# Score rows laid out as (d, copy), a new order of the second stage's round, and values stored by place in a group of 16

**Profiler page.** How to read it: one execution, slowest core, us unless ns; L and a number is a source line. 1 busy time by engine, 2 the same in 40 slices (tenths; PEclk the granted TensorE clock), 3 DMA queues, 4 the chain that set the end, 5 groups by cost and what they waited for, 6 DMA issues and landing times.

```text
span 570.1 us, 16742 instructions
## 1 busy us (share of the span) xinstructions
PE 521.4 (91%) x4700; PEld 334.7 (59%) x4700; DVE 421.2 (74%) x1116; ACT 359.2 (63%) x786; POOL 388.0 (68%) x852
## 2 busy tenths in 40 slices
PE   3999997617999999999999999999999999999995
PEld 2555454304666666666666666666666666666663
DVE  6789995424777887787777878777777887787852
ACT  1667675304766676776666767776666777766662
POOL 1667785603777777777777777777777777777763
PEclk9999998756999999999999999999999999999999
DMA  7599899993979898989797988989798989893211
GB/s 225 174 257 297 291 249 233 206 169 58 132 112 135 119 144 111 140 115 147 122 147 112 127 126 114 138 106 140 117 144 111 141 106 144 138 148 67 60 32 37
DMA packets 144898, 81.09 MB, mean 142 GB/s; under 512 B 101818, under 2 KB 130272, under 8 KB 144864
## 3 DMA queue, kind: packets, MB, share of 16 engines
q1 hardware_dynamic: 144864, 80.69, 86.1%
HBM read 56.12 MB, written 23.76 MB: 140 GB/s over the span
## 4 chain that ended last, share of the span: by engine, by line
PE 66%; issue 10%; ACT 8%; POOL 5%; DMA 4%; SPq 4%; DVE 2%; ACTq 0%; POOLq 0%; DVEq 0%
PE qbank L588 13%; PE pvbank L521 11%; PE qbank L570 8%; PE bank L485 8%; PE pvbank L529 7%; PE bank L504 7%; PE bank L510 4%; ACT onT L679 4%; PE qbank L415 3%; PE qbank L556 3%; POOL qp L834 2%; DMA qin<-q_scratch 2%; ACT pm L647 2%; POOL rs L825 1%; SPq L316 1%
## 5 line engine op out<-in xcount | busy, mean ns | idle before, releaser
L771 DVE TENSOR_REDUCE mx<-bank 128x3 f32<-128x432 f32 (+1 forms) x384 | 199.6, 547 | 54.9 <-PE bank L485 54.5
L647 ACT ACTIVATE pm<-bank 128x512 f32<-128x512 f32 x256 | 153.6, 600 | 25.4 <-PE bank L504 19.5
L485 PE MATMUL bank<-kg,qs 113*128 113x144 bf16 x1024 | 121.8, 231 | 6.3 <-DVE mx L771 3.5
L485 PEld LDWEIGHTS bank<-kg,qs 113*128 113x128 bf16 x1024 | 79.6, 99 | 44.8 <-issue 25.2
L663 ACT COPY x2T<-qbank 128x256 f32<-128x256 f32 x64 | 23.8, 372 | 111.8 <-PE qbank L556 111.8
L504 PE MATMUL bank<-qs,kg 116*128 116x256 bf16 x512 | 78.3, 274 | 13.9 <-DMA qs<-mt 13.8
L778 DVE STREAM_TRANSPOSE ot<-pvbank 128x512 f32<-128x512 f32 x64 | 45.9, 717 | 45.8 <-PE pvbank L529 45.8
L588 PE MATMUL qbank<-wf,onT 128*128 128x256 f32 x256 | 72.4, 405 | 7.6 <-ACT onT L679 1.9
L861 POOL TENSOR_TENSOR mp<-mx,zero 128x16 bf16<-128x16 f32 x64 | 14.1, 220 | 89.7 <-DVE mx L771 89.7
L521 PE MATMUL pvbank<-pm,vm 128*32 128x256 f32 x1024 | 69.3, 389 | 1.4 <-issue 1.4
L570 PE MATMUL qbank<-wcen,x2T 128*128 128x256 f32 x256 | 69.3, 393 | 0.9 <-ACT x2T L663 0.9
(11 more groups left out here) (76 smaller groups left out, 798.7 us busy)
## 6 DMA issues: line engine op xcount, KB each, us to landing
qin<-q_scratch SPq DMA_DIRECT2D x96, 256.0 KB, 6.2
q_scratch<-qp SPq DMA_DIRECT2D x16, 768.0 KB
vm<-v_scratch SPq DMA_DIRECT2D x64, 144.0 KB, 4.4
xt<-in_x SPq DMA_DIRECT2D x16, 512.0 KB, 5.1
xr<-in_x SPq DMA_DIRECT2D x32, 256.0 KB, 6.3
out_y<-ob SPq DMA_DIRECT2D x32, 256.0 KB, 3.6
kt<-k_scratch SPq DMA_DIRECT2D x96, 24.0 KB
k_scratch<-kp SPq DMA_DIRECT2D x16, 96.0 KB
```

What stands on the lines that cost most here:

```text
L485: mm = pe.matmul(tile[:, (i - first) * GWIN:(i - first + 1) * GWIN], qs[0:KMASK, u % RING, g, 8 * hp:8 * hp + 8].rearrange("k h q -> k (h ...
L647: act.activation(pm[:, par, 2 * j:2 * j + 2].rearrange("p g c -> p (g c)"), tile[:, :], ACT.Exp, scale=SCALE).then_inc(s_ex, 1)
L771: dve.tensor_reduce(mx[:, u % 2, first:past], sbank[j % 2][:, 0:(past - first) * GWIN].rearrange("p (k c) -> p k c", c=GWIN), AX.X, ALU.ma ...
```

**Old kernel.**

| what | before |
|---|---|
| time, median of 3 | 572.37 us |
| time of the profiled execution | 571.9 us |
| its span | 570.1 us |
| TensorE busy | 521.4 us (91%) |
| VectorE busy | 421.2 us (74%) |
| ScalarE busy | 359.2 us (63%) |
| GpSimd busy | 388.0 us (68%) |
| DMA packets | 144898, of which 101818 under 512 B |
| TensorE busy, 300 to 375 us | 73.62 of 75.00 us |

**Computes.**

```
def attn(x):                                  # LN(x) comes in
    q = (x @ Wq.T).reshape(b, t, 16, 16)
    k = x @ Wk.T                              # one key head of 16
    v = x @ Wv.T
    logits = einsum('btnh,bsh->bnts', q, k) * 16 ** -0.5
    mask = abs(pos[:, None] - pos[None, :]) <= 64
    probs = softmax(where(mask, logits, -1e30))
    return einsum('bnts,bsh->btnh', probs, v).reshape(b, t, 256) @ Wf.T + bf
def ffn(h):
    return h @ W.T + b + h @ (up_aux @ (lora_up @ (lora_down @ down_aux))).T
x = x + attn(layernorm(x))
x = x + ffn(layernorm(x))
```

**Patch.** Three things change. The 96 score rows are laid out as (d, copy): a copy's 16 rows are every sixth partition instead of 16 neighbours, in the loads of queries and of keys. The second stage's round has a new order on TensorE, ScalarE and VectorE, and the output projection writes another part of PSUM (wfbank). The values in DRAM lie by their place in a group of 16, so a tile is stored with four DMAs, and each partition of a block's values is loaded as one run. The first loads of queries and keys at the end of the first stage are spread over other steps.

```diff
@@ -28,6 +28,7 @@
 KWIN = P + 2 * WINDOW
 UNITS = 2 * GROUPS
 LP = SEQ + 2 * WINDOW
+LPC = LP // GQ
 
 KB = BPS + 2
 KT = (TJ + 2) * P
@@ -87,7 +88,7 @@
           edge_row, query_rows, key_rows, rest_rows, own_group, mean_rows, ident, ident_b, out):
     q_scr = nc.dram_tensor("q_scratch", (TILES, P, PARTS * FC, TILE), BF16, kind="Internal").ap()
     k_scr = nc.dram_tensor("k_scratch", (KV, BATCH * KB, PARTS, P), BF16, kind="Internal").ap()
-    v_scr = nc.dram_tensor("v_scratch", (BATCH * LP, VW), F32, kind="Internal").ap()
+    v_scr = nc.dram_tensor("v_scratch", (GQ, BATCH * LPC, VW), F32, kind="Internal").ap()
 
     ctx = ExitStack()
     with ctx:
@@ -168,6 +169,7 @@
         qbank = ctx.enter_context(nc.psum_tensor("qbank", [P, FC, 512], F32))
         pvbank = ctx.enter_context(nc.psum_tensor("pvbank", [P, 2, 512], F32))
         wbank = pvbank[:, 0]
+        wfbank = pvbank[:, 0, 256:512]
         sbank, tbank, trbank, dbank = bank[0:2], bank[2:4], qbank[:, 0], qbank[:, 1]
 
         s_early = sem("s_early")
@@ -278,8 +280,10 @@
                     sp.dma_start(k_scr[0:HD].rearrange("r (b l) a t -> r b l (a t)", b=BATCH)[:, :, at],
                                  zero[0:HD].bitcast(BF16)).then_inc(s_halo, 16)
                 for at in (0, WINDOW + SEQ):
-                    sp.dma_start(v_scr.rearrange("(b l) c -> l b c", b=BATCH)[at:at + WINDOW],
-                                 zero[0:WINDOW, 0:BATCH * VW]).then_inc(s_halo, 16)
+                    chunks = slice(at // GQ, (at + WINDOW) // GQ)
+                    for b in range(BATCH):
+                        sp.dma_start(v_scr.rearrange("r (b l) c -> r b l c", b=BATCH)[:, b, chunks],
+                                     zero[0:GQ, 0:WINDOW // GQ * VW]).then_inc(s_halo, 16)
 
             def p1(s, u):
                 ld, pj, vt, sv = s + 4, s, s - 1, (u - 1) % SLOTS
@@ -296,14 +300,15 @@
                                  kp[:, u].rearrange("p a t -> p (a t)")).then_inc(s_stq[u], 16)
                 if there(vt, TILES):
                     wait(sp, s_vn, vt + 1)
-                    at = vt * TILE + (vt * TILE // SEQ) * (LP - SEQ) + WINDOW
-                    sp.dma_start(v_scr[bass.ds(at, TILE), :].rearrange("(j p) c -> p j c", p=P),
-                                 vn[:, sv]).then_inc(s_stv[sv], 16)
-
-
-
-            Q_ROWS = ((0, 0), (HD, 0), (2 * HD, 0), (3 * HD, 1), (4 * HD, 1), (5 * HD, 2))
-            K_ROWS = ((0, 0), (HD, 1), (2 * HD, 2), (3 * HD, 1), (4 * HD, 2), (5 * HD, 2))
+                    at = vt * (TILE // GQ) + (vt * TILE // SEQ) * (LPC - SEQ // GQ) + WINDOW // GQ
+                    for j in range(TJ):
+                        sp.dma_start(v_scr[:, bass.ds(at + j * GROUPS, GROUPS), :].rearrange("r l c -> l r c"),
+                                     vn[:, sv, j]).then_inc(s_stv[sv], 16)
+
+
+
+            Q_PART = (0, 0, 0, 1, 1, 2)
+            K_PART = (0, 1, 2, 1, 2, 2)
 
             def q_load(t, par, first, past):
 
@@ -312,9 +317,10 @@
 
                         wait(sp, s_qs, BPT * (t - 1))
                         wait(sp, s_qin, 16 * Q_DMAS * t)
-                    for row, part in Q_ROWS[first:past]:
+                    for copy in range(first, past):
+                        part = Q_PART[copy]
                         sp.dma_start(
-                            qin[row:row + HD, par].rearrange("d (h c) t -> d h (c t)", c=FC).bitcast(BF16),
+                            qin[copy:KROWS:Q_DMAS, par].rearrange("d (h c) t -> d h (c t)", c=FC).bitcast(BF16),
                             q_scr[bass.ds(t, 1), :, part * FC:(part + 1) * FC].rearrange(
                                 "o (d h) c t -> d (o h) (c t)", d=HD)).then_inc(s_qin, 16)
 
@@ -324,8 +330,8 @@
                     at = key_block(t * BPT)
 
                     wait(sp, s_kc, BPT * (t - 1) + 1)
-                    for row, part in K_ROWS:
-                        sp.dma_start(kt[row:row + HD, par].bitcast(BF16).rearrange("d (j t) -> d j t", t=P),
+                    for copy, part in enumerate(K_PART):
+                        sp.dma_start(kt[copy:KROWS:Q_DMAS, par].bitcast(BF16).rearrange("d (j t) -> d j t", t=P),
                                      k_scr[0:HD, bass.ds(at, TJ + 2), part]).then_inc(s_k, 16)
                     sp.dma_start(kt[KROWS:KEDGE, par].bitcast(BF16), edge_row[:, bass.ds(at * P, KT)]
                                  ).then_inc(s_k, 16)
@@ -341,10 +347,10 @@
                 if there(vb, BLOCKS):
                     sl = (u - 1) % RING
                     wait(sp, s_pv, 2 * (vb - 3))
-                    at = vb * P + (vb // BPS) * (LP - SEQ)
-                    row = v_scr[bass.ds(at, P), :]
+                    at = vb * GROUPS + (vb // BPS) * (LPC - SEQ // GQ)
+                    row = v_scr[0, bass.ds(at, GROUPS), :]
                     sp.dma_start(vm[:, sl], bass.AP(row.tensor, row.offset, [
-                        [VW, P], [GQ * VW, GROUPS + 1], [1, VW]])).then_inc(s_v[sl], 16)
+                        [VW, GROUPS], [BATCH * LPC * VW, GQ], [1, (GROUPS + 1) * VW]])).then_inc(s_v[sl], 16)
                 if u % 2 == 0 and there(xb_, BLOCKS):
                     wait(sp, s_x2, xb_ - XRING + 2)
                     sp.dma_start(xr[:, u % XRING:u % XRING + 2], x[bass.ds(xb_ * P, 2 * P), :].rearrange(
@@ -370,14 +376,17 @@
             def first_tiles(s):
 
                 if s == 10:
-                    sp.wait_ge(s_halo, 16 * 4)
+                    sp.wait_ge(s_halo, 16 * (2 + 2 * BATCH))
                     for i in range(3):
                         sp.wait_ge(s_stq[i], 16 * S_DMAS)
-                t = (s - 10) // 3
-                if 10 <= s < 16:
-                    q_load(t, t, (s - 10) % 3 * 2, (s - 10) % 3 * 2 + 2)
-                if s in (12, 14):
-                    k_load(t, t)
+                if s in (10, 11):
+                    q_load(0, 0, s - 10, s - 9)
+                elif s in (12, 13):
+                    q_load(0, 0, 2 * (s - 11), 2 * (s - 10))
+                elif s in (14, 15):
+                    q_load(1, 1, 2 * (s - 14), 2 * (s - 13))
+                if s == 13:
+                    k_load(0, 0)
 
             for s in range(-2, TILES):
                 p1(s, s % SLOTS)
@@ -388,8 +397,10 @@
                         sp.dma_start(dst, src).then_inc(s_mask, 16)
                 first_tiles(s)
             loads(0, 0)
+            q_load(1, 1, 4, Q_DMAS)
             for i in range(2):
-                sp.wait_ge(s_stv[i], 16)
+                sp.wait_ge(s_stv[i], 16 * TJ)
+            k_load(1, 1)
             loads(1, 1)
             p1(TILES, 0)
             sp.wait_ge(s_mask, 16 * len(masks))
@@ -397,7 +408,7 @@
             step(3, 3)
             for i in range(SLOTS):
                 sp.wait_ge(s_stq[i], 16 * S_DMAS * TILES // SLOTS)
-                sp.wait_ge(s_stv[i], 16 * TILES // SLOTS)
+                sp.wait_ge(s_stv[i], 16 * TJ * TILES // SLOTS)
             p2_loop(sp, step, 4, BLOCKS + 6)
             for par in range(2):
                 sp.wait_ge(s_out[par], 16 * BLOCKS // 4)
@@ -515,6 +526,9 @@
                 wait(pe, s_v[u % RING], 16 * (n // RING + 1))
                 for a in range(2):
                     wait(pe, s_ot, n)
+                    if a == 0:
+
+                        wait(pe, s_x2, n)
                     wait(pe, s_ex, STU * n + 2 * (a + 1))
                     for k in range(HG):
                         g = HG * a + k
@@ -566,12 +580,10 @@
                                  idb[:]).then_inc(s_mtp, 1)
                 if there(e, BLOCKS):
                     wait(pe, s_x2T, e + 1)
+                    wait(pe, s_yl, e)
                     for k in range(FC):
                         mm = pe.matmul(dbank[:, 0:WIDTH], x2T[:, k], wcen[:, k], start=(k == 0), stop=(k == FC - 1))
                     mm.then_inc(s_ffn, 1)
-                s(2)
-                st(2)
-                st(3)
                 if there(b, BLOCKS):
                     wait(pe, s_on, b + 1)
                     wait(pe, s_mt, seen(b + 3))
@@ -579,14 +591,18 @@
                     for k in range(FC):
                         mm = pe.transpose(trbank[:, k * P:(k + 1) * P], on[:, k], idf[:])
                     mm.then_inc(s_ntp, 1)
+                s(2)
+                st(2)
+                st(3)
                 s(3)
-                s(4)
                 if there(b, BLOCKS):
                     wait(pe, s_onT, b + 1)
-                    wait(pe, s_yl, b)
+                    wait(pe, s_x2, b)
                     for k in range(FC):
-                        mm = pe.matmul(dbank[:, 0:WIDTH], onT[:, k], wf[:, k], start=(k == 0), stop=(k == FC - 1))
+                        mm = pe.matmul(wfbank, onT[:, k], wf[:, k], start=(k == 0),
+                                       stop=(k == FC - 1))
                     mm.then_inc(s_wf, 1)
+                s(4)
                 s(5)
                 st(4)
 
@@ -667,23 +683,23 @@
```

(25 more changed lines are left out.)

**Estimate beforehand.** The prediction took TensorE's second-stage rounds, closed serially through ScalarE's late query copy, as the bound: net 1.1 us times 62 rounds is 68 us. Sum: 572 + 68 - 5 at the hand-over = 635 us, range 612 to 658.

**Effect.** The kernel now needs 15.7% more time.

| | before | after |
|---|---|---|
| time, median of the runs | 572.37 us | 662.12 us (660.64 to 664.05) |
| ratio to before, 95% interval | | 1.157 (1.152 to 1.162) |
| span of the profiled execution | 570.1 us | 659.4 us |
| weight load of the first times_v starts | 135.1 us | 145.1 us |
| from the first to the last of the 64 times_v | 422.8 us | 502.3 us |

The lower three rows split the difference of the spans, 89.3 us: the rounds of the second stage take 79.5 us more, the way to the first of them 10.0 us, the end 0.2 us less. times_v is the step that multiplies the attention by the values; its weight loads open each round of TensorE, and the rounds are read from their starts. Most are 6.64 us before and 7.90 or 7.91 us after.

A forecast was written before the change was run, and what follows sets the result against it.

The forecast's parts named there:

- The serial tail: Second-stage round's end: last matmuls, exp, copy and release become serial, 1.93 us where it was 0.29, adding 1.64 a round.
- What the new order gives back: Second-stage rounds: earlier onT removes the output projection's wait, 0.28 us each; rest matmuls' wait for the exp shrinks, 0.25.
- Four value stores a tile cost issue time, not path: Value stores, four a tile: they take issue time but do not lengthen the path; no time was added for them.
- 5 us back at the hand-over: Hand-over: of TensorE's one wait of about 14 us for the transfer into qs, shorter queues and spread rows return 5.
- The steady rounds do not wait for DMA: Second stage's steady rounds: long runs for the values relieve DMA, but these rounds do not wait for it.

**Why the prediction had the cause right and the size too small.**

The kernel became 89.75 us slower, 572.37 to 662.12 us. The main cause is the place of one ScalarE instruction: the copy of the next block's queries (the query copy) stands behind the exp of the rest tile, the scores of the keys that a window has beyond its first 128. That exp needs the last matmuls of TensorE's round, and TensorE's next round does not begin without the copy. With that copy alone moved back ahead of the exp the changed kernel took 600.52 us, 61.6 us less; with that copy alone moved late the kernel before took 675.33 us, 103 us more.

The sum was 635 us (612 to 658), made of +68 us in the rounds of the second stage and -5 us at the hand-over, the way from the first stage to the first round. The profiles show +79.5 us in the rounds and +10.0 us at the hand-over. A round is measured between the starts of times_v, attention times values, which opens it.

- **The serial tail: right, and 0.11 us a round too large.** From the start of the round's last matmuls to the next times_v, the prediction added wait, exp, copy and release end to end, 1.93 us in place of 0.29, so +1.64. Moving the copy alone, in the kernel before, gave rounds of 8.16 to 8.17 us where they were 6.64, +1.53. The copy starts 0.28 us after the exp starts (404.22 and 404.50 in the changed kernel), though the exp is listed with 0.38 us: the two overlap in the trace, so starts have to be subtracted, not durations added.
- **What the new order gives back: 0.53 us a round was forecast, 0.26 came.** The wait of the output projection for its input, the copy onT, went away (0.28 us forecast). The other 0.25 us did not come. It was to be part of the 0.41 us that the weight load of the rest tile's matmuls stands, which the trace put down to the exp; after the change that exp ends 2 us ahead of the load, and the load still stands 0.41 us. In both kernels it starts 1.00 us behind the start of times_v, whose matmuls take 1.07 us, and in a round at a lower granted clock, where they took 1.85 us, it stood 0.81 us: it waits for the matmuls of times_v ahead of it. This is the step that failed in the rounds: a wait was booked as a gain although its named releaser had ended early. The trace of before already showed it: the exp ran from 304.60 to 304.98, the load stood from 305.03 and started at 305.44. Net 1.27 us a round instead of 1.11; over the 63 steps from the first times_v to the last that is 80 us, where the prediction took 62 steps and 68 us.
- **"Four value stores a tile cost issue time, not path": wrong.** SyncE's program issues all DMA in order. One store took 1.2 us of its queue; four take about 4 us (4.50 in the tile shown). Over eight tiles of the first stage the mean went from 5.37 to 6.05 us. With the copy put back, returning to one store a tile (and to the value loads in short runs that go with it) brought the first times_v from 143.8 to 128.6 us, 15.2 us, and the transfer into qs for which TensorE waits at the hand-over left the queue 15.3 us earlier. So the stores cost about 15 us there, with the share of the value loads not run apart. This failed step is the larger part of the miss: the hand-over came out 15 us above the forecast, the rounds 11.5 us.
- **"5 us back at the hand-over": right, but hidden.** The prediction took 5 of the 14 us that TensorE waits for the transfer into qs. With the copy early and the stores back at one a tile, that wait is 8.4 us in place of 14.1, and the first times_v started 6.5 us earlier than in the kernel before: the transfer went out 2.1 us earlier, and the first times_v followed it by 6.7 us in place of 11.1. What is left of the change in that run (rows, steps of the loads, order of the round) gave that together; the parts were not run apart. Moving the first loads back to their old steps while four stores stayed did not help, it cost 2.3 us in one run. The three terms, -6.5 us, +15.2 us for the stores and +1.3 us for the late copy, add up to the 10.0 us measured.
- **"The steady rounds do not wait for DMA": right.** Under the same order of work, with the copy early, the 63 steps took 442.5 us with the long runs and 441.9 us with the short ones, at 78819 and 144899 packets.
- **What stayed unforeseen.** With the copy back, the rounds still take 19.7 us more than before. The trace shows ScalarE standing 0.23 or 0.37 us a round for TensorE's transpose that feeds onT, beside rounds that are 0.26 or 0.43 us longer, and the query copy, still last, moves by that. But moving onT back on ScalarE alone made the round 7.38 us, since TensorE's earlier output projection then waits 0.73 us for it. So the new order as a whole costs 0.3 us a round when the copy is early, and gives 0.26 us back when it is late. What makes the transpose late was not run apart and stays open; in every other round VectorE's product ahead of it took 1.00 us, in the rounds between 0.43.

Put together, step by step from the changed kernel: copy back 61.6 us, one value store 16.1 us, and 584.38 against 572.37 us leaves 12 us, in which the rounds are +19.1 and the hand-over -6.5 us.

**What to carry to other kernels.**

When a change moves an instruction within an in-order program, find what the neighbouring engine waits for at its loop head, and follow that value through the new place: a copy for which the next round already waits (0.17 us here) cannot go behind anything that needs the round's last result. Before counting a wait as a gain, compare the end of its named releaser with the start and end of the wait: if the releaser was done early, as here before the wait began, look for what the engine itself still had running. And count the issuing queue like an engine: add up its busy time per tile before splitting one transfer into four, even when bytes and packets stay the same.

**What the runs showed of the hardware.**

Fewer packets, or the same number on other rows, took less of DMA's time without making the kernel faster. With the same number of packets as the kernel before (144899 and 144898), the run with one value store and the new row layout had the hardware queue's packets take 57.1% of the engines' span, where it was 86.1%, and a query load landed in 4.0 us where it took 6.2 us. Its query rows go to every sixth partition instead of 16 neighbours; its order of work differs too, so the layout is a likely cause, not one that was run alone. The table in the Trainium skill's page "DMA: Bandwidth & Descriptors", section "The descriptor swizzle", gives, for a transfer to 128 partitions, four neighbouring partitions to one port; by it, as an estimate, 16 neighbours fall on 4 ports and 16 rows six apart on 13 or 14. The landing times agree with that direction.

TensorE's granted clock fell in single rounds of the two kernels with the late copy, in which TensorE's matmuls pause 1.42 us at every round's head; in the other five it fell in no steady round. In the kernel before with the copy late, six rounds took 9.74 to 10.07 us in place of 8.17, after pauses like those of the others. One of them stands in the first row, with the round behind it (window; busy us and instructions of PE, PEld, DVE, ACT and POOL; granted clock, DMA share, GB/s):

```profile
302.70:312.80 10.10, 8.22 (x65) 5.10 (x65) 5.28 (x13) 4.61 (x11) 5.15 (x13) 0.83 0.24 38
312.80:321.00 8.20, 6.78 (x65) 4.45 (x65) 5.30 (x13) 4.54 (x10) 4.41 (x12) 1.00 0.92 133
```

A granted clock of 0.83 is part of the round at 1.2 GHz and the rest at 2.4 GHz. The six rounds make about 10 of that run's 103 us; the changed kernel had one such round (9.34 us), besides its first ones.
